# Counting only the ends of nodes and window groups in the set-up of a graph network, and shifting the firsts from them

### What does this kernel compute?

```python
_o = jnp.argsort(dst, stable=True)
src = src[_o]
dst = dst[_o]
...
row, col = (edge_index[0], edge_index[1])
n = x.shape[0]
m = jnp.concatenate([x[row], x[col], edge_attr], axis=1)
h = jnp.maximum(m @ W1 + b1, 0.0)
h = jnp.maximum(h @ W2 + b2, 0.0)
h = h @ W3 + b3
s = jax.ops.segment_sum(h, col, num_segments=n)
cnt = jax.ops.segment_sum(jnp.ones((h.shape[0], 1), h.dtype), col, num_segments=n)
agg_mean = s / jnp.maximum(cnt, 1.0)
agg_max = jax.ops.segment_max(h, col, num_segments=n)
```

### What was edited?

Only the counts with `is_le` are made, for nodes and for windows. The firsts are those counts moved on by one node (by five nodes for the windows): two matmuls against matrices that hold a shifted diagonal move a value to another partition, and for the wrap from the top partitions into the next column the second one reads one column to the left. GpSimd builds these matrices, and clears the padding of `xT` and `x` in VectorE's place. The node counts are cut into two batches of columns (13 and 12) that release their gathers separately, the gathers of boundary tiles go ahead of those of the source tiles, fourteen window counts stand ahead of the evaluation of the rows and eleven behind it, and the cell arithmetic comes last. The loads of `x` are issued ahead of the store of the turned source list, and the zeroing of `spread` begins as soon as `zeros` is cleared.

```diff
--- before.py
+++ after.py
@@ -147,18 +147,20 @@
         it_tile, it_low = ph.sb("it_tile", [P, IG]), ph.sb("it_low", [P, IG])
         it_idx = ph.sb("it_idx", [P, IG], I32)
         node_win_i, node_win = ph.sb("node_win_i", [P, NC], I32), ph.sb("node_win", [P, NC])
-        node_rem, ends = ph.sb("node_rem", [P, NC]), ph.sb("ends", [P, 2, NC])
+        node_rem, ends = ph.sb("node_rem", [P, NC]), ph.sb("ends", [P, 1 + NC])
+        shifts = ph.sb("shifts", [P, 4, P])
...
         hits = ph.sb("hits", [P, T])
-        bound_tile = ph.sb("bound_tile", [P, 2, NC])
-        bound_idx = ph.sb("bound_idx", [P, 2, NC], I32)
-        rows = ph.sb("rows", [P, 2, NC, P], I32)
-        below = ph.sb("below", [P, 2, NC, P])
-        in_row = ph.sb("in_row", [P, 2, NC])
+        bound_tile = ph.sb("bound_tile", [P, NC])
+        bound_idx = ph.sb("bound_idx", [P, NC], I32)
+        rows = ph.sb("rows", [P, NC, P], I32)
+        below = ph.sb("below", [P, NC, P])
+        in_row = ph.sb("in_row", [P, NC])
+        total = ph.sb("total", [P, 1 + NC])
         nid_i = ph.sb("nid_i", [P, NC], I32)
         dst_rows = ph.sb("dst_rows", [P, NC, M])
         heads = ph.sb("heads", [P, M])
@@ -169,6 +171,9 @@
         last_in, zeroed, got_rows, idx_ready, copied = (ph.sem(n) for n in ("last_in", "zeroed", "got_rows", "idx_ready", "copied"))
         stored, dv, po, first_ready, spread = (ph.sem(n) for n in ("stored", "dv", "po", "first_ready", "spread"))
         spread_zero = ph.sem("spread_zero")
+        blank, shifting, totalled, ended, shifted = (ph.sem(n) for n in ("blank", "shifting", "totalled", "ended", "shifted"))
+        LATER = 14
+        COLUMNS = ((0, 13), (13, NC))
         head_in, it_ready, got_its, celled, cells_turned, cells_out = (ph.sem(n) for n in (
             "head_in", "it_ready", "got_its", "celled", "cells_turned", "cells_out"))
         src_f, src_t = ph.sb("src_f", [P, T]), ph.sb("src_t", [P, T // P + 1, P], I32)
@@ -184,13 +189,13 @@
             sp.dma_start(wab[:, M:2 * M], io["L0_gnn_W1"][F:2 * F, :]).then_inc(loaded, 16)
             sp.dma_start(keep["dst"][:, :], io["dst_pm"]).then_inc(loaded, 16)
             sp.dma_start(keep["head_idx"][:, :], column(io["dst_heads"])).then_inc(loaded, 16)
+            sp.dma_start(xT[:, 0:N], io["xT"]).then_inc(loaded, 16)
+            sp.dma_start(keep["x"][:, 0:FULL, :], chunked(io["x"], 0, FULL * P)).then_inc(loaded, 16)
+            sp.wait_ge(cleared, 2)
+            sp.dma_start(keep["x"][0:REST, FULL, :], io["x"][FULL * P:N, :]).then_inc(loaded, 16)
             sp.wait_ge(src_turned, 2)
             sp.dma_start(dram["src_tiles"][0:T // P * P, :].rearrange("(g p) e -> p g e", p=P), src_t[:, 0:T // P, :]).then_inc(src_st, 16)
             sp.dma_start(dram["src_tiles"][T // P * P:T, :], src_t[0:T % P, T // P, :]).then_inc(src_st, 16)
-            sp.wait_ge(cleared, 2)
-            sp.dma_start(xT[:, 0:N], io["xT"]).then_inc(loaded, 16)
-            sp.dma_start(keep["x"][:, 0:FULL, :], chunked(io["x"], 0, FULL * P)).then_inc(loaded, 16)
-            sp.dma_start(keep["x"][0:REST, FULL, :], io["x"][FULL * P:N, :]).then_inc(loaded, 16)
             sp.wait_ge(copied, 1)
             sp.dma_start(chunked(dram["table_src"]), proj[:, :, :]).then_inc(stored, 16)
             sp.dma_start(chunked(dram["table_dst"]), dst_rows[:, :, :]).then_inc(stored, 16)
@@ -199,7 +204,7 @@
 
         @block.scalar
         def _(act):
-            act.wait_ge(cleared, 3)
+            act.wait_ge(blank, 1)
             spread_d = dram["spread"][0:EP, :].rearrange("(p n) f -> p (n f)", p=P)
             for k in range(EP * M // P // 3200):
                 act.dma_start(spread_d[:, 3200 * k:3200 * (k + 1)], zeros[:, 0:3200]).then_inc(spread_zero, 16)
@@ -223,21 +228,31 @@
                                       fill=1.0, base=0, pattern=[[-1, P]], channel_multiplier=1))
             s.mark(pool.iota(nid_i[:, :], [[P, NC]], 0, 1))
             s.mark(pool.iota(tile_no[:, :], [[1, T2]], 0, 0))
-
-            pool.wait_ge(it_ready, 1)
-            for of, to in ((io["dst_tiles"], it_dst), (dram["src_tiles"], it_src)):
-                if of is dram["src_tiles"]:
-                    pool.wait_ge(src_st, 32)
+            pool.wait_ge(po, s.n)
+            pool.memset(xT[:, N:NP], 0.0).then_inc(cleared, 1)
+            pool.wait_ge(cleared, 1)
+            pool.memset(keep["x"][:, FULL, :], 0.0).then_inc(cleared, 1)
+            pool.wait_ge(cleared, 2)
+            s.do(pool.memset(shifts[:, :, :], 0.0))
+            for k, base in enumerate((1, 1 - P, ND5, ND5 - P)):
+                s.do(pool.affine_select(out=shifts[:, k, :], in_=shifts[:, k, :], compare_op=ALU.not_equal,
+                                        fill=1.0, base=base, pattern=[[-1, P]], channel_multiplier=1))
+            pool.sem_inc(shifting, 1)
+
+            def steps_of(of, to):
                 for g in range(IG):
                     pool.indirect_dma_start(to[:, g, :], None, of,
                                             bass.IndirectOffsetOnAxis(it_idx[:, g:g + 1].bitcast(U32), 0)).then_inc(got_its, 16)
-            pool.wait_ge(idx_ready, 1)
-            for k in range(2):
-                for c in range(NC):
-                    pool.indirect_dma_start(rows[:, k, c, :], None, io["dst_tiles"],
-                                            bass.IndirectOffsetOnAxis(bound_idx[:, k, c:c + 1].bitcast(U32), 0)
-                                            ).then_inc(got_rows, 16)
-            pool.wait_ge(got_rows, 16 * 2 * NC)
+
+            pool.wait_ge(it_ready, 1)
+            steps_of(io["dst_tiles"], it_dst)
+            for n, (lo, hi) in enumerate(COLUMNS):
+                pool.wait_ge(idx_ready, n + 1)
+                for c in range(lo, hi):
+                    pool.indirect_dma_start(rows[:, c, :], None, io["dst_tiles"],
+                                            bass.IndirectOffsetOnAxis(bound_idx[:, c:c + 1].bitcast(U32), 0)).then_inc(got_rows, 16)
+            pool.wait_ge(src_st, 32)
+            steps_of(dram["src_tiles"], it_src)
             pool.wait_ge(spread_zero, 16 * (EP * M // P // 3200))
             pool.wait_ge(first_ready, 1)
             spread_to_edges(pool, dram, keep, dst_rows, heads, stored, spread)
@@ -255,6 +270,18 @@
                 ins = pe.matmul(pp[:, c // 8, F * (c % 8):F * (c % 8 + 1)], xT[:, P * c:P * c + P], wab[:, :],
                                 start=True, stop=True)
             ins.then_inc(projected, 1)
+
+            def moved(of, k, at):
+                for n in range(2):
+                    ins = pe.matmul(pp[:, 3, at:at + NC], shifts[:, k + n, :], of[:, 1 - n:1 - n + NC], start=(n == 0), stop=(n == 1))
+                ins.then_inc(shifted, 1)
+
+            pe.wait_ge(shifting, 1)
+            pe.wait_ge(copied, 1)
+            pe.wait_ge(totalled, 1)
+            moved(total, 0, P)
+            pe.wait_ge(ended, 1)
+            moved(ends, 2, 2 * P)
             pe.wait_ge(celled, 1)
             pe.wait_ge(src_turned, 2)
             for k, of in enumerate((cell_f, low_f)):
@@ -266,10 +293,10 @@
 
         @block.vector
         def _(dve):
-            dve.memset(xT[:, :], 0.0).then_inc(cleared, 1)
-            dve.memset(keep["x"][:, :, :], 0.0).then_inc(cleared, 1)
-            dve.memset(zeros[:, :], 0.0).then_inc(cleared, 1)
+            dve.memset(zeros[:, :], 0.0).then_inc(blank, 1)
             s = Steps(dve, dv)
+            s.mark(dve.memset(total[:, 0:1], 0.0))
+            s.mark(dve.memset(ends[:, 0:1], 0.0))
             dve.wait_ge(src_in, 16)
             dve.tensor_copy(src_f[:, :], keep["src"][:, :]).then_inc(src_real, 1)
             dve.wait_ge(last_in, 16)
@@ -293,12 +320,12 @@
             s.do(dve.tensor_copy(it_idx[:, :], it_tile[:, :]))
             dve.tensor_scalar(it_low[:, :], it_low[:, :], float(ND5), None, ALU.mult).then_inc(it_ready, 1)
 
-            for k, op in enumerate((ALU.is_lt, ALU.is_le)):
-                for c in range(NC):
-                    s.do(dve.tensor_scalar(hits[:, :], tile_last[:, :], keep["nid"][:, c:c + 1], None, op, ALU.add,
-                                           accum_out=bound_tile[:, k, c:c + 1]))
-            s.do(dve.tensor_scalar(bound_tile[:, :, :], bound_tile[:, :, :], float(T - 1), None, ALU.min))
-            dve.tensor_copy(bound_idx[:, :, :], bound_tile[:, :, :]).then_inc(idx_ready, 1)
+            for lo, hi in COLUMNS:
+                for c in range(lo, hi):
+                    s.do(dve.tensor_scalar(hits[:, :], tile_last[:, :], keep["nid"][:, c:c + 1], None, ALU.is_le, ALU.add,
+                                           accum_out=bound_tile[:, c:c + 1]))
+                s.do(dve.tensor_scalar(bound_tile[:, lo:hi], bound_tile[:, lo:hi], float(T - 1), None, ALU.min))
+                dve.tensor_copy(bound_idx[:, lo:hi], bound_tile[:, lo:hi]).then_inc(idx_ready, 1)
 
             dve.wait_ge(loaded, 16 * 7)
             dve.wait_ge(projected, 1)
@@ -308,7 +335,37 @@
```

(68 more changed lines are left out.)

### What does the profiler show before the change?

One profiled execution on the slowest core, in us unless ns is written; L12 is line 12 of the kernel. 1 busy time (PEld: TensorE's weight loads), 2 busy tenths in 40 slices (PEclk: granted clock), 3 DMA queues, 4 the chain that ended last, 5 costly groups with the idle time before them and its releaser, 6 DMA issues. The chain is left out here.

```text
span 4415.9 us, 59376 instructions
## 1 busy us (share of the span) xinstructions
PE 2842.1 (64%) x19382; PEld 2072.4 (47%) x19382; DVE 2988.6 (68%) x4550; ACT 1238.1 (28%) x1942; POOL 1820.7 (41%) x1799
## 2 busy tenths in 40 slices
PE   1055555555525577689789789634766767774497
PEld 1033333333313344456556556423656656663365
DVE  9477777777532788746646556627778778784796
ACT  0011111111111577445345345300111111111284
POOL 4577777777740122000000000047777777771000
PEclk9977777777756798899899899855877877877698
DMA  5066666666621688344144134124566556561252
GB/s 186 22 152 169 165 169 176 172 172 166 152 47 76 251 325 316 146 158 159 51 155 159 68 140 160 42 51 90 106 118 119 108 115 123 108 123 36 84 201 88
DMA packets 736961, 598.41 MB, mean 136 GB/s; under 512 B 485479, under 2 KB 675748, under 8 KB 713324
## 3 DMA queue, kind: packets, MB, share of 16 engines
q1 hardware_dynamic: 462650, 389.91, 31.2%
q0 software_dynamic: 62880, 140.49, 11.4%
q10 hardware_dynamic: 211282, 66.03, 6.2%
HBM read 395.62 MB, written 200.61 MB: 135 GB/s over the span
## 5 line engine op out<-in xcount | busy, mean ns | idle before, releaser
L498 POOL DMA_INDIRECT ms_got_s<-table_src,ms_st_src x782 | 798.1, 1021 | 246.3 <-issue 235.8
L1588 POOL DMA_INDIRECT sh_got_s<-sheaf_src,sh_st_src x782 | 772.5, 988 | 243.3 <-issue 237.7
L1067 DVE CUSTOM_DVE_ANT_0 c_xs<-c_pa,c_logs 128x1024 f32<-128x1024 f32 (+1 forms) x400 | 379.2, 968 | 196.3 <-PE c_pa L1178 116.6
L126 POOL DMA_INDIRECT spread<-dst_tab,first_idx x25 | 24.3, 970 | 1131.6 <-DVEq L100 1124.3
L1011 PE MATMUL c_pa<-c_esT,c_v 128*64 128x128 f32 (+1 forms) x5000 | 400.9, 287 | 85.9 <-DVE c_esT L1081 59.4
L1770 PE MATMUL sh_pin<-ident,sh_term 128*128 128x128 f32 x3200 | 416.5, 298 | 24.9 <-DVEq L1686 24.9
L1770 PEld LDWEIGHTS sh_pin<-ident,sh_term 128*128 128x128 f32 x3200 | 414.1, 215 | 26.4 <-DVEq L1686 26.4
L1011 PEld LDWEIGHTS c_pa<-c_esT,c_v 128*64 128x64 f32 (+1 forms) x5000 | 278.7, 139 | 224.5 <-issue 119.8
L1178 PE MATMUL c_pa<-c_kT,c_q_st 64*128 64x512 f32 (+1 forms) x800 | 344.4, 552 | 43.1 <-DVE c_peaks L1067 27.6
L993 PE MATMUL c_pa<-ident,c_xs 128*128 128x128 f32 x2500 | 370.7, 287 | 0.0
L1037 ACT ACTIVATE c_xs<-c_xs,c_neg 128x1536 f32<-128x1536 f32 x200 | 317.7, 1589 | 57.9 <-DVE c_neg L1076 57.7
(11 more groups left out here) (365 smaller groups left out, 5016.4 us busy)
## 6 DMA issues: line engine op xcount, KB each, us to landing
c_logs<-logs SPq DMA_DIRECT2D x75, 1562.5 KB, 6.5
prefix<-ms_sums SPq DMA_DIRECT2D x44, 1792.0 KB
logs<-c_logs SPq DMA_DIRECT2D x25, 1562.5 KB, 7.9
at_logs<-logs SPq DMA_DIRECT2D x25, 1562.5 KB
runs<-ms_out_t ACTq DMA_DIRECT2D x200, 128.0 KB
sh_cont<-cont SPq DMA_DIRECT2D x100, 256.0 KB
sums<-sh_out_t ACTq DMA_DIRECT2D x100, 256.0 KB
ms_seq<-in_dst_seq SPq DMA_DIRECT2D x200, 64.1 KB
```

Source lines behind the costliest of these rows:

```text
L498: pool.indirect_dma_start(got_s[u][:, i, q, :], None, dram["table_src"], bass.IndirectOffsetOnAxis(st_src[u][:, i, q:q + 1].bitcast(U32), ...
L1067: dve.tensor_tensor_reduce(xs[:, lo:lo + m], scores(b, lo, m), logs[:, lo:lo + m], 1.0, -3e38, ALU.add, ALU.max, self.peaks[:, b:b + 1]).t ...
L1588: pool.indirect_dma_start(got_s[r][:, 4 * i + k, :], None, dram["sheaf_src"], bass.IndirectOffsetOnAxis(st_src[u][:, i, k:k + 1].bitcast(U ...
```

### How fast was the old version?

| | |
|---|---|
| time, median of 3 runs | 4413.01 us (4412.38 to 4413.6) |
| the profiled execution: its own time | 4417.68 us |
| the profiled execution: span in the trace | 4415.9 us |
| busy over the span, PE / DVE / ACT / POOL | 2842.1 / 2988.6 / 1238.1 / 1820.7 us |
| mean granted TensorE clock | 0.806 |
| busy from 0 to 209 us, PE / DVE / ACT / POOL | 17.90 / 151.56 / 7.28 / 98.24 us |
| DMA share of 25 to 40 us, of 60 to 80 us | 1.01, 0.02 |

### What was predicted before the run?

The prediction took the set-up's chain of waits (compares, gathers, evaluation, scatters) as what to shorten. Scatters beginning 78 us earlier, less some 2 us of longer tail, save 76 us: 4413 - 76 = 4337 us, range 4324 to 4354.

### Faster or slower?

The edit saved 1.6% of the run time.

The changed kernel took 4343.49 us (median of 4 runs, 4341.07 to 4349.87) against 4413.31 us before: 69.8 us less, a ratio of 0.9844 (95% interval 0.9827 to 0.9861). A second timing of both, on another occasion, gave 4339.66 against 4412.55 us: 72.9 us less, a ratio of 0.9835 (0.9817 to 0.9853).

A forecast was written before the change was run, and what follows sets the result against it.

The forecast's parts named there:

- A barrier ends the phase, so its saving comes off the whole: Set-up: a barrier ends it at 208.8 us, so time saved ahead of it, 76 us, comes off the whole kernel.
- Gathers step at about 1.25 us, (49.7 + 14.9) / 50 plus rounding: GpSimd's gathers in the set-up: each was taken to need about 1.25 us from one to the next.
- GpSimd still starts near 25.6 us: Start of GpSimd's gathers in the set-up: expected unchanged near 25.6 us, with 11 destination gathers first, to 39.3 us.
- The fear that early zeroing would hold this broadcast back: Set-up: earlier zeroing competes with the two broadcasts that the compares need, which may cost some us.
- Boundary gathers to 70.6, source gathers to 84.4 us: GpSimd's line in the set-up: 25 boundary gathers in two batches end at 70.6 us, 11 source gathers at 84.4.
- VectorE waits a few us for the projection: VectorE in the set-up: free at 53 us, it waits a few us for 10.9 us of matmuls ending at 52 to 60.
- Fourteen window compares bring it to about 74, just when the rows land: VectorE after the projection: fourteen window compares end at about 74 us, when the gathered rows land.
- Evaluation to first scatter, 10 us, so 84 to 86 us, scatters from 85.5: Set-up: evaluation falls from 16.3 to 10 us, both 6.9 us passes halved; scatters begin near 85.5 in place of 163.34.
- The tail grows by some 2 us: First scatter to set-up end: the 45.4 us stay and grow some 2 us, as cell arithmetic runs beside the scatters.
- The throttle as the way to a slower kernel: Later phases: clock falling from 0.806 to 0.78 adds about 95 us, ending near 4432 us; chance of slower 0.02.

### Why was the prediction right in its sum, and where its steps missed?

The forecast was 4337 us (4324 to 4354); the measured times are 4343.5 and, timed again, 4339.7 us.

The main cause of the shorter time: the set-up ends 76.9 us earlier (131.86 in place of 208.78 us), as a chain of gathers and compares ahead of 25 scatters got shorter: the first scatter was issued at 86.53 us in place of 163.34. Counting only ends is the larger part: with that alone put into the old kernel the set-up ended 52.3 us earlier and the kernel took 4374.4 us. The new order alone, with both counts kept, ended the set-up 27.3 us earlier and took 4385.1 us.

- *A barrier ends the phase, so its saving comes off the whole.* The sum said 76 us and the set-up gave 76.9. Of it 69.8 and 72.9 us reached the medians. This is the term that left the first measured median 6.5 us above the forecast: the rest of the kernel was taken as constant, and from run to run it is not. The kernel before ran from 4399.9 to 4416.7 us within one timing, and behind the set-up the profiled executions of seven runs lie between 4201.8 and 4219.1 us. Whether counting only ends also costs a few us there stays open: with it alone 52.3 us came off the set-up and 41.6 us off the median.
- *Gathers step at about 1.25 us, (49.7 + 14.9) / 50 plus rounding.* The step was right, the sum was not: it gives 1.29 us. A gather took 0.94 us and stood 0.30 us behind the last one; what lifts the mean is no rounding but three of the 50 gathers, which took 1.32, 2.15 and 1.93 us beside VectorE's cell arithmetic.
- *GpSimd still starts near 25.6 us.* Missed: it started at 22.71 us (23.41 in a second profile), since VectorE no longer clears `xT` and `x` first, and the broadcast that the compares need was there at 6.7 us. The fear that early zeroing would hold this broadcast back came to 1.98 us of waiting (2.65 in the second profile), less than the clears had cost.
- *Boundary gathers to 70.6, source gathers to 84.4 us (the gathers of the tiles on the boundary of each column of nodes, and the 11 of the source list behind them).* They ended at 68.1 and 84.1 us. The second number was met by two errors: 2.9 us of earlier start, and 2.3 us lost to one source gather of 3.25 us in place of 0.94 that met VectorE's compare of the rows. In a kernel with the clears and the loads of `x` in their old places that compare came behind the last source gather, and all eleven took 0.94 us.
- *VectorE waits a few us for the projection (the 50 matmuls on `x`), ready at 52 to 60 us, since its loads start earlier.* It came at 58.9 us and the wait was 8.67 us. It is not a detail: with the clears and the loads of `x` back in their old places this wait grew to 15.96 us and the first scatter moved by 10.3 us. Issuing the loads 18.9 us earlier made the projection start 8.7 us earlier.
- *Fourteen window compares bring it to about 74, just when the rows land.* They brought it to 76.04 us, and the rows had landed some 6 us before: with the source gathers ahead of the boundary gathers again, the last of these was issued 24.8 us later and the first scatter came 18.9 us later. It was VectorE's line behind the projection, and not these gathers, that set the first scatter.
- *Evaluation to first scatter, 10 us, so 84 to 86 us, scatters from 85.5.* It took 86.53 - 76.04 = 10.5 us (the terms named, 16.3 - 6.9 + 1, make 10.4), and they began at 86.53 us. The two halved passes are 3.49 us each, and the shift is 1.02 us on TensorE.
- *The tail grows by some 2 us.* The tail, from the first scatter to the next phase, stayed at 45.3 us, and this is the step that failed: it left out a second term. The growth came as forecast: the scatters and the stores behind them took 37.1 us in place of 35.1, with four scatters of 1.21 to 1.95 us in place of 0.97 beside the cell arithmetic. But the idle time behind them, ahead of the next phase, shrank from 10.30 to 8.24 us, and the prediction put that at nothing. It goes with the counts: 8.22 to 8.25 us in all five profiles of kernels that count only ends, 10.30 and 10.33 us in the two with both counts. Why is open.
- The throttle as the way to a slower kernel: the mean granted clock went from 0.806 to 0.803, which is what leaving out 76.9 us at the set-up's clock of 1.00 gives. TensorE was busy 2855.0 us in place of 2842.1, and 2835.5 in the second profile.

That 76 and 76.9 us lie so close is in part luck: the scatters began 1 us later than forecast, and the tail was 2 us shorter.

So the order matters through two things at once: what stands in GpSimd's line ahead of the gathers whose result VectorE needs, and when the loads arrive that VectorE needs before it.

### What carries over to other kernels?

Where an engine issues a long line of gathers in program order, count the gathers (here 1.25 us each, 25 fewer) and then put those first whose result another engine must still work on; gathers whose result is needed only later fill the time of that work. If a sorted list gives both the end of item n and the start of item n+1, compute one of them and shift it: here two shifts over partitions cost 1.02 and 1.05 us on an idle TensorE, and saved 25 gathers and 50 compares; the matrices for them took GpSimd 2.4 us ahead of its first gather, where it had to wait anyway. And model both chains that meet at the join: the changed kernel has GpSimd ready at 84.1 us and VectorE at 85.7 us, so by estimate VectorE's line alone can give 1 to 2 us (GpSimd stood still 2.43 us ahead of the first scatter, and 1.28 us in the second profile), and anything beyond needs both. A load that is issued earlier need not land as much earlier: here 18.9 us at the issue were 8.7 us at the matmuls that wait for it.

### What did the runs show of the hardware?

A gather issued by GpSimd is held up by some of VectorE's instructions and not by others. Beside compares with an accumulator (1.03 to 1.05 us each) gathers keep 0.94 us. The same holds beside the `TENSOR_REDUCE` of 128x3200 (3.49 us). Beside the `TENSOR_TENSOR` of 128x3200, int32 and f32 from on-chip memory into f32, one gather took 3.25 us in the changed kernel and 4.17 us in its second profile, and with both counts put back, where two such compares follow each other, one gather each took 3.77 and 3.09 us. Each time the gather ended 0.8 us after the compare did (80.36 against 79.53 us in the changed kernel), as if it waited for its end and then did its work. Beside the integer shifts, the cast and the cell arithmetic three gathers took 1.58, 2.16 and 1.93 us in the old order with only ends counted.

The Trainium skill, page "SBUF — State Buffer", section "Who interferes with whom", tells of a port pair that VectorE and GpSimd share as an exclusive lock, and of a VectorE instruction with two inputs in on-chip memory that contends with a GpSimd instruction that reads there. The stretched gathers agree with that (3.25 us beside 3.49 us). The same section says that a `tensor_tensor` was seen not to stall a transfer issued by GpSimd; here it did, four times, and for gathers by an index the measurement decides.

The attention phase, the same code in all kernels, took 290.7 to 292.0 us where its mean granted clock was 0.87 and 294.7 to 297.0 us where it was 0.86.
